# Token mixer: terms of lag 3 and more made by ACT and POOL, the rest summed from the farthest lag to the nearest

### Which function is being tuned?

```python
def _L1_attn_b_ref(x, Wu, bu, Wv, bv, Wo, bo, zero, pos):
    ...
    n, b, e = x.shape
    shortcut = x
    xn = _simple_rmsnorm(x)
    u = jax.nn.silu(jnp.einsum('nbe,de->nbd', xn, Wu) + bu)
    v = jax.nn.silu(jnp.einsum('nbe,de->nbd', xn, Wv) + bv)
    vh = v.transpose(1, 0, 2).reshape(b, n, H, HD).transpose(0, 2, 1, 3)
    oh = _toeplitz_causal_fft(vh, zero, pos)
    o = oh.transpose(0, 2, 1, 3).reshape(b, n, D1).transpose(1, 0, 2)
    o = u * o
    out = jnp.einsum('nbd,ed->nbe', o, Wo) + bo + shortcut
    return out
x = x + _L1_attn_b_ref(_layernorm(x, axis=-1), ...)
```

### What does the change do?

DVE now sums from the farthest of its lags to lag 0. It handles lags 0 to 2 only. For n of 3 and more ACT scales every v[i] with n - i of at least 3 into a new buffer `far`, two halves of 128x512 for each i, at the end of the front of batch n-1. From n = 4, POOL adds these n-2 terms into slot 0, with n-3 additions of 128x1024, behind the shortcut of batch n-1 and ahead of the factors of batch n+1. DVE adds the result in with its first term. The wait for the SiLU of batch n moves to lag 0.

```diff
+    FAR = 3
...
+        far = st.sb("far", [P, 2, B - FAR, FEAT, S], F32)
...
                 pool.tensor_tensor(x, x, norm.out[:, p, :, :], ALU.add).then_inc(shortcut.sem, 1)
+                if FAR < n + 1 < B:
+                    add_far(n + 1)
+
+            def add_far(n):
+                for i in range(1, n - FAR + 1):
+                    hold(pool, scaled.sem, scaled_count(n, i))
+                    hold(pool, far_added.sem, far_count(n - 1) + i - 1)
+                    pool.tensor_tensor(far[:, n % 2, 0, :, :], far[:, n % 2, 0, :, :], far[:, n % 2, i, :, :], ALU.add).then_inc(far_added.sem, 1)
...
+                if FAR <= n + 1 < B:
+                    scale_far(n + 1)
+
+            def scale_far(n):
+                act.wait_ge(silu_ready.sem, silu_ready.at(n - FAR))
+                act.wait_ge(gated_ready.sem, gated_ready.at(n - 2))
+                for i in range(n - FAR + 1):
+                    for c in range(FEAT):
+                        at = c * B + n - i
+                        act.activation(far[:, n % 2, i, c, :], vT[:, c, i, :], ACT.Copy, scale=k.coef[:, at:at + 1]).then_inc(scaled.sem, 1)
...
             def back(n, p):
-                dve.wait_ge(silu_ready.sem, silu_ready.at(n))
                 dve.wait_ge(gated_ready.sem, gated_ready.at(n - 1))
-                for lag in range(n + 1):
+                dve.wait_ge(silu_ready.sem, silu_ready.at(n - 1))
+                nearest = min(n, FAR - 1)
+                if n >= FAR:
+                    dve.wait_ge(scaled.sem, scaled_count(n, 0))
+                    if n > FAR:
+                        dve.wait_ge(far_added.sem, far_count(n))
+                for lag in range(nearest, -1, -1):
+                    if lag == 0:
+                        dve.wait_ge(silu_ready.sem, silu_ready.at(n))
                     for c in range(FEAT):
                         scale = k.coef[:, c * B + lag:c * B + lag + 1]
-                        if lag:
+                        if lag < nearest:
                             dve.wait_ge(taps[c].sem, counts[c])
                             did(c, dve.scalar_tensor_tensor(mixed[:, c, :], vT[:, c, n - lag, :], scale, mixed[:, c, :], ALU.mult, ALU.add))
+                        elif n >= FAR:
+                            did(c, dve.scalar_tensor_tensor(mixed[:, c, :], vT[:, c, n - lag, :], scale, far[:, n % 2, 0, c, :], ALU.mult, ALU.add))
                         else:
-                            did(c, dve.tensor_scalar(mixed[:, c, :], vT[:, c, n, :], scale, None, ALU.mult))
+                            did(c, dve.tensor_scalar(mixed[:, c, :], vT[:, c, n - lag, :], scale, None, ALU.mult))
```

More of the change, by code:

```diff
@@ L2761, in token_mixer, with far_count, scaled_count @@
         x_added = st.counter("x_added", 1, 2)
+        scaled = st.counter("scaled")
+        far_added = st.counter("far_added")
         norm.also_read = shortcut
+        def far_count(n):
+            return sum(m - FAR for m in range(FAR, n + 1))
+        def scaled_count(n, i):
+            return FEAT * (sum(m - FAR + 1 for m in range(FAR, n)) + i + 1)
         block = st.block()
```

### What did one profiled run look like?

How to read it: one execution, slowest core, us unless ns; L and a number is a source line. 1 busy time by engine, 2 the same in 40 slices (tenths; PEclk the granted TensorE clock), 3 DMA queues, 4 the chain that set the end, 5 groups by cost and what they waited for, 6 DMA issues and landing times. The chain is left out here.

```text
span 1659.0 us, 33454 instructions
## 1 busy us (share of the span) xinstructions
PE 1304.9 (79%) x11130; PEld 840.2 (51%) x11130; DVE 1046.8 (63%) x3087; ACT 800.0 (48%) x1364; POOL 840.7 (51%) x1273
## 2 busy tenths in 40 slices
PE   4775889658988888869993588888999977867386
PEld 3664889622333333359992233333455545634364
DVE  3675545368788878635555676766676526769765
ACT  1452223114666666732330366666555547544374
POOL 3267665353435555656553666666444215365342
PEclk9996999857999999979995688889999979978798
DMA  6201332373223232323223000000000000000001
GB/s 180 48 30 54 78 81 74 89 180 69 72 71 81 75 79 73 115 61 83 75 62 113 1 1 2 1 1 1 2 2 2 2 1 1 1 1 1 1 1 51
DMA packets 86229, 79.40 MB, mean 48 GB/s; under 512 B 11712, under 2 KB 76096, under 8 KB 85761
## 3 DMA queue, kind: packets, MB, share of 16 engines
q1 hardware_dynamic: 72082, 54.83, 13.4%
q0 software_dynamic: 8640, 17.84, 3.3%
q10 hardware_dynamic: 5340, 4.59, 1.2%
HBM read 45.94 MB, written 31.28 MB: 47 GB/s over the span
## 5 line engine op out<-in xcount | busy, mean ns | idle before, releaser
L1423 ACT ACTIVATE grp_pt<-ps 128x1024 f32<-128x1024 f32 (+2 forms) x320 | 244.3, 799 | 217.3 <-PE ps L1500 139.6
L2400 DVE TENSOR_REDUCE soft_mx<-ps 128x2 f32<-128x1024 f32 (+3 forms) x256 | 201.5, 819 | 51.8 <-PE ps L2203 50.9
L2081 ACT ACTIVATE arena<-ps 128x768 f32<-128x768 f32 (+1 forms) x192 | 167.0, 881 | 91.4 <-PE ps L2236 89.1
L1022 POOL DMA_INDIRECT products<-moe_product,moe_rows_in x142 | 136.8, 963 | 121.3 <-DVE moe_product L1115 105.9
L1039 ACT ACTIVATE moe_hid<-ps 128x512 f32<-128x512 f32 x142 | 84.7, 597 | 204.4 <-PE ps L1068 204.4
L1068 PE MATMUL ps<-moe_rT,moe_W_now 128*128 128x128 f32 x1136 | 156.9, 283 | 10.9 <-DVE moe_rT L1107 6.1
L1982 POOL TENSOR_SCALAR_AFFINE_SELECT arena<-arena 128x256 f32<-128x256 f32 (+1 forms) x192 | 92.6, 485 | 142.2 <-ACT arena L2081 141.5
L1520 PE MATMUL ps<-grp_pt,grp_vpad 128*32 128x160 f32 (+4 forms) x2048 | 149.4, 401 | 16.9 <-POOL grp_pt L1365 16.6
L1068 PEld LDWEIGHTS ps<-moe_rT,moe_W_now 128*128 128x128 f32 x1136 | 143.7, 198 | 13.3 <-DVE moe_rT L1107 10.5
L1365 POOL TENSOR_SCALAR_AFFINE_SELECT grp_pt<-grp_pt 128x256 f32<-128x256 f32 (+1 forms) x192 | 104.3, 551 | 81.9 <-ACT grp_pt L1423 80.6
L841 POOL DMA_INDIRECT sorted_rows<-route_row,route_target x128 | 127.9, 999 | 34.1 <-issue 30.2
(11 more groups left out here) (363 smaller groups left out, 2820.6 us busy)
## 6 DMA issues: line engine op xcount, KB each, us to landing
moe_rows_in<-sorted_rows SPq DMA_DIRECT2D x142, 65.0 KB, 1.9
route_stacks<-soft_scratch_k SPq DMA_DIRECT2D x32, 192.0 KB
arena<-products SPq DMA_DIRECT2D x8, 512.0 KB, 8.1
arena<-products SPq DMA_DIRECT2D x4, 768.0 KB, 8.1
soft_scratch_q<-soft_parts SPq DMA_DIRECT2D x16, 192.0 KB, 2.8
route_stacks<-soft_scratch_q SPq DMA_DIRECT2D x32, 96.0 KB
soft_scratch_k<-soft_parts SPq DMA_DIRECT2D x14, 192.0 KB, 2.8
products<-moe_product,moe_rows_in POOLq DMA_INDIRECT x142, 2.2
```

The lines of the kernel that those rows point to most:

```text
L1022: pool.indirect_dma_start(k.products, bass.IndirectOffsetOnAxis(rows_in[:, s % RING, DEST_COL:DEST_COL + 1].bitcast(U32), 0), product[:, s ...
L1423: act.activation(at.pair(pt[:, s % 2, :], pair, seg)[:, :, 0:w], ring[(chunks_before(m) + c) % 2][:, :, 0:w], ACT.Exp, scale=scale).then_i ...
L2081: act.activation(LATENT.pair(pt[:, s % 2, :], pair, seg)[:, :, 0:w], ring[second_turn(n, c) % RING3][:, :, 0:w], ACT.Exp, scale=scale).the ...
L2400: ins = dve.tensor_reduce(mx[:, tile, half, :, r], ring[first_turn(n, d) % RING3][:, :, at:at + keys], AX.X, ALU.max)
```

### How fast was the old version?

| what | us |
|---|---|
| median of 3 runs | 1650.66 (1650.48 to 1656.94) |
| profiled execution | 1660.81 |
| its span | 1659.0 |
| token mixer in it, first norm of batch 0 to last residual add | 1457.2 to 1554.3 |
| start of DVE's norm of batches 0 to 7 | 1457.2, 1464.1, 1472.5, 1481.9, 1492.1, 1502.5, 1513.6, 1526.4 |
| DVE busy in 1500 to 1513, 1513 to 1527, 1527 to 1540 | 12.32, 13.97, 12.97 |
| POOL busy in the same | 10.29, 8.44, 1.26 |
| ACT busy in the same | 4.45, 5.90, 4.62 |

### What did the forecast say?

The mixer was taken as bound by DVE, nearly without a gap from batch 4 on. Less work and POOL's additions gave -17.8 + 20 = +2 us; with late norms and shorter last sums, 4 us more: 1655 us, range 1644 to 1665.

### Did it help?

About level: a run takes 0.44% more time than it did.

The changed kernel takes 1658.94 us (median of 16 runs, 1651.26 to 1662.47), the kernel before 1651.11 us in the same comparison. The ratio is 1.0044 with a 95% interval of 1.0029 to 1.0059: slower by about 7 us. The ratio is inside 0.5%, but its interval ends just beyond.

A forecast was written before the change was run, and what follows sets the result against it.

The forecast's parts named there:

- DVE's work less by 17.8 us: DVE's sums in the mixer: 20 scalar_tensor_tensor and 10 plain scalings fewer, 13.4 + 4.4 = 17.8 us less.
- The additions take 20 us from DVE: Mixer: POOL's large additions and DVE's work do not overlap; ten additions of 128x1024 take 20 us from busy DVE.
- The norms of batches 6 and 7 come 5 to 8 us late because the factors stand behind the additions: POOL's program: two or three additions ahead of the 6.2 us factor chain make these norms 5 to 8 us later.
- The last two sums win most of that back, but the last sum waits for four POOL additions: Mixer's end: 8 and 10 DVE operations fewer, about 11 us together, offset most lateness; last sum waits for four additions.
- ACT has room for 18 us of scalings: ACT, half idle, gets 30 scalings of about 0.6 us, 18 us, if they cost what its copy does.
- the forecast's remark that with POOL's additions free the time would be about 1633 us: Whole kernel: were POOL's additions free for DVE, the time would be about 1633 us.
- The feared way to a clearly slower time: POOL's additions, held up between DVE's operations, take 3.3 us each and drag factor chains: 8 us more, 1663 us.
- the row that the forecast named: Profile row of ten DVE terms, 7.71 us where 6.7 was due, with POOL's 128x512 addition, 1.57 us, inside.
- its first two terms: Mixer: 17.8 us less DVE work and 20 us taken from DVE by POOL's additions, together +2 us.
- the rest, for which it put 2 us: Mixer: later norms, less what the shorter last two sums win back, bringing +2 us to 4 us more.

### Why was the prediction right, and where its steps were not?

The forecast was 1655 us, range 1644 to 1665, most likely within 0.5%; measured were 1658.94 us, a ratio of 1.0044 (1.0029 to 1.0059). **The main cause: POOL's ten additions of 128x1024, 2.5 us each, stop DVE's operations on SBUF.** With the additions and ACT's scalings both cut to 128x4 the mixer, from its first norm instruction to its last residual addition, took 84.2 us. With the additions alone put back at full size it took 105.0 us, as in the changed kernel. Of these 20.8 us, 18.9 are in DVE's own time, which is the mixer less DVE's waits in it. That is more than the 16.1 us of work which the change takes from DVE.

- **DVE's work less by 17.8 us.** The operations left out were counted and priced at 0.67 and 0.44 us, the lengths of two rows over their counts. Without full-size additions DVE's own time in the mixer fell from 82.5 to 66.4 us, 16.1 less. The 1.7 us between can be read off. The ten plain scalings follow each other every 0.39 us, not 0.44: 0.5 us. The rest is POOL's shortcut addition of 128x512, which falls on other operations of DVE when the sums are shorter: it takes 0.6 and 1.0 us more from the norms of batches 6 and 7 and 0.7 from the sum of batch 6, and no longer the 1.0 us from the sum of batch 5.
- **The additions take 20 us from DVE.** This was worked out from one row, ten terms that took 7.71 us where 6.7 was due, with a POOL addition of half the size inside, and scaled by two and by ten. Measured: 85.1 against 66.4 us, 18.7 us, or 1.9 for each addition of 2.5. The step held. It also held for another place of the additions: with those of batches 4 to 6 moved behind the factors (POOL's chain of small operations that the next norm waits for) they stopped the norms of batches 5 to 7 in place of the sums of batches 4 and 5, and DVE's own time was 85.4 us. The Trainium skill, SBUF — State Buffer, section "Who interferes with whom", states that VectorE and GpSimd share a port pair under an exclusive lock, which binds VectorE's operations with two SBUF inputs or in a two-port mode, and leaves those with one input alone outside such a mode. The trace agrees: scalar_tensor_tensor was stopped (six in 12.7 us in place of 4.1), the norm's tensor_scalar was stopped (6.12 us for 1.12), and the statistics, with one input, took 0.86 us beside the same addition. In which mode the tensor_scalar ran no trace shows.
- **The norms of batches 6 and 7 come 5 to 8 us late because the factors stand behind the additions.** Right in direction, wrong in cause. Counted from the first norm they started at 62.4 and 78.3 us where they had started at 56.3 and 69.1, so 6.0 and 9.2 us late; with both helpers' work small they started at 56.3 and 67.1. DVE's waits for factors rose from 12.1 to 16.9 us, 4.8 more, but with small additions and scalings they were 16.4 us, and with full additions moved behind the factors also 16.4. The wait comes from the shorter sum: the factor chain, 6.2 us before, was hidden under the sums of 10 and 12 operations and left 0.64 us of wait behind the one of 8; six operations leave 1.7. That is the main part of why, of the 16.1 us taken from DVE, only 12.9 would have reached the end of the mixer even with both helpers nearly free. Standing behind the additions cost about 0.5 us of wait in the changed kernel, where DVE was stopped over the same time; the lateness of the norms is mainly that stopping. The place in the queue is not harmless in itself. With the additions replaced by small dependent operations that touch almost no data and don't stop DVE, the mixer took 101.8 us, though these held POOL for 35.3 us in place of 24.7.
- **The last two sums win most of that back, but the last sum waits for four POOL additions.** The 11 us by which the forecast let these sums win back were already in its 17.8. The last sum didn't wait: the four additions ran from 1531.4 to 1542.0 us and stretched the sum of batch 6 to 12.7 us, and the sum of batch 7 began at 1546.65 without a wait and took 4.1 us.
- **ACT has room for 18 us of scalings.** This step failed. They were priced well, 0.71 us long and 18.9 us in all, but taken as free because ACT was half idle. With the additions cut to 128x4 the scalings alone held the mixer at 96.2 us, against 84.2 with both cut: 12.0 us. They stand ahead of the next batch's norm factor in ACT's order, so the whole front of that batch, transpose, matmuls and SiLU, starts late, and POOL's factors start late behind additions that wait for them. In the changed kernel this is hidden under the 20.8 us of the additions: with the scalings cut the mixer stayed at 105.0. That the forecast of the time did not suffer from it is luck. It sinks the forecast's remark that with POOL's additions free the time would be about 1633 us. It was 1651.2, and 1636.3 only with the scalings cut too.

The feared way to a clearly slower time, POOL's additions stretched to 3.3 us each, did not come: they took 2.47 us. The estimate was 2.5, twice the shortcut addition's 1.26 us where nothing holds it up; the row that the forecast named has 1.57.

The sum as measured in the mixer, 97.1 us before and 105.0 after: 16.1 us less work, 18.7 us of stopping, 5.2 us more waiting, 4.8 of it for factors. That is 7.8 us more, and the two mixers differ by 7.9. The forecast had 4 us: its first two terms were each too large by 1 to 2 us, errors that cancel, and the rest, for which it put 2 us, is 5.2. Reversing the order of the sum is no part of it: alone it gave a ratio of 1.0007 (0.9985 to 1.0030) and a mixer of 97.0 us against 97.1.

The remaining times of the program, before and behind the mixer, were not taken apart; they vary by several us between executions of one kernel.

### What carries over to other kernels?

Before work moves from DVE to POOL, look in the trace for a place where a POOL operation already runs beside DVE's, and read how long both take there: here one row gave 1.0 us lost for 128x512, and ten additions of 128x1024 then took 18.7 us from DVE. Half idle is not free: ask what stands behind the new work in that engine's program. Here the mixer was 12.9 us shorter with both helpers' work cut; ACT's scalings alone took 12.0 us of that back and POOL's additions alone 20.8, so repairing one of them alone showed no gain over the kernel before. When several engines are added to one job, cut each part to almost nothing alone and then both; the two costs overlapped (20.8 and 12.0 us, together 20.8), which no single cut would have shown. And when an engine is held busy in place of an operation, read from the trace for how long: here it was 35.3 us where 24.7 were meant.

### What did the runs show of the hardware?

- POOL's addition of 128x1024 on SBUF took 2.3 to 2.8 us, and DVE's norm or scalar_tensor_tensor beside it stood still for most of it, 1.9 us on average over the ten; BATCH_NORM_STATS2 on SBUF at the same moment took its usual 0.86 us for four.
- It works the other way too, but not for every DVE operation alike: a pow of 128x4 on POOL took 1.01 us alone, 1.39 us amid DVE's scalar_tensor_tensor, and 2.60 us when DVE's two gate multiplications of 128x512, and the residual addition behind them, fell on it. Why back-to-back tensor_tensor shut POOL out while scalar_tensor_tensor let it in after some tenths of a us was not tried.
- ACT's scaling of 128x512 from SBUF to SBUF took 0.71 us, with starts 0.62 us apart (6.22 us for ten), and DVE's operations beside it kept their length: with the additions small and the scalings full DVE's own time in the mixer was 66.8 us against 66.4 with both small.
- PE's last sixteen output matmuls took 3.78 us at a granted clock of 0.50 (1.2 GHz), behind 3.51 us without work, and 2.05 us at 1.00 (2.4 GHz), behind 1.61 us.
